# A graph layer and a mixture of experts on one core: shared layer, router and routing moved into the stage that finishes the nodes

## What was changed

`route` is gone. The shared layer, the router's choice, the slots and the scatter of row numbers run inside `finish_nodes`. The transposed rows stay in SBUF for five tiles (`x2T`) and are not stored; the residual stays in a ring of 11 tiles (`xin`) until the shared layer has been added, and is stored once. The choice of expert is made in batches of 8, 8, 8, 8, 8, 6 and 3 tiles; a row's place goes to a region of its expert of fixed size, since the counts of all experts are not known yet, and the experts' tiles find their region by a table (`trow_of`). The logits are computed transposed and turned back. VectorE, not GpSimd, adds `beta` and `bs2`. PSUM has one buffer for each of the transposed rows, the up-projection and the down-projection. The first bank's weights are loaded into the part of `acc` that has been read. All loops of `finish_nodes`, `experts` and `combine` are unrolled; `combine` gathers into 26 buffers by indices in place, where it copied them through six small buffers.

Taken out (parts):

```diff
...
-                    act.dma_start(x2T_d[bass.ts(n * S + j, P), :], x2T[:, j % 2]).then_inc(x2T_stored[j], 16)
...
-                    sp.dma_start(xT[:, j], x2T_d[tile, :]).then_inc(xT_in[j], 16)
...
-                    sp.dma_start(ix[:, j:j + 1], perm[:, bass.ds(n * S + j, 1)]).then_inc(ix_in[j], 16)
...
-                    sp.dma_start(ix[:, s:s + 1], slot[:, bass.ds(t, 1), 1]).then_inc(ix_in[s], 16)
...
```

Put in (parts; the lists `steps([(lag, work), ...])` give the order of the work in an engine's queue, and how many tiles each piece lags):

```diff
+REGION = (NE - 1) * NT + ET
...
+    SH = 3
+    R, Z, XR = 3, 8 + SH, SH + 2
+    BATCHES = (8, 8, 8, 8, 8, 6, 3)
...
+        psY = ps(c, "psYF", [P, 2, D])
+        psX = ps(c, "psXF", [P, 1, D])
+        psU = ps(c, "psUF", [P, 1, D])
+        psD = ps(c, "psDF", [P, 1, D])
+        psS = ps(c, "psSF", [P, 1, D])
...
+                def load(t):
+                    if t >= R:
+                        sp.wait_ge(hT_turned, t - R + 1)
+                    sp.dma_start(xp[:, t % R], xp_d[t * P:(t + 1) * P, :]).then_inc(xp_in[t % R], 16)
+                def load_x(t):
+                    if t >= Z:
+                        sp.wait_ge(z_stored[t % Z], 16 * (t // Z))
+                    if t == NT - 1:
                         sp.wait_ge(x_zero, 1)
...
+                        sp.dma_start(xin[0:LAST, t % Z], a["x"][t * P:N, :]).then_inc(x_in[t % Z], 16)
                     else:
...
+                        sp.dma_start(xin[:, t % Z], a["x"][t * P:(t + 1) * P, :]).then_inc(x_in[t % Z], 16)
+                def store_z(t):
+                    sp.wait_ge(z_ready, t + 1)
+                    sp.dma_start(z_d[t * P:(t + 1) * P, :], xin[:, t % Z]).then_inc(z_stored[t % Z], 16)
+                def load_expert(t):
+                    for e in range(NE):
+                        if region_of(e) == t:
+                            sp.wait_ge(heads_added, (t + 1) * H)
+                            load_weights(sp, "sp", e)
+                steps([(0, load), (2, load_x), (5, load_expert), (7 + SH, store_z)])
...
+                def deviation_out(t):
+                    pool.wait_ge(ve_ready, 2 * t + 1)
+                    nc.gpsimd.tensor_tensor(rstd[:, t % 2, 0:1], ve[:, t % 2, 0:1], halfneg[:], ALU.pow).then_inc(rstd_ready, 1)
+                def deviation_res(t):
+                    pool.wait_ge(ve_ready, 2 * t + 2)
+                    nc.gpsimd.tensor_tensor(rstd[:, t % 2, 1:2], ve[:, t % 2, 1:2], halfneg[:], ALU.pow).then_inc(rstd_ready, 1)
+                    pool.wait_ge(rstd_ready, 3 * t + 2)
+                    nc.gpsimd.tensor_scalar(nmr[:, t % 2:t % 2 + 1], mv[:, t % 2, 1, 0:1], -1.0, rstd[:, t % 2, 1:2],
+                                            ALU.mult, ALU.mult).then_inc(rstd_ready, 1)
+                def scatter(t):
+                    if t == 0:
+                        pool.wait_ge(filled, 16)
+                    k, first, _ = batch_at(t)
+                    if t == first:
+                        pool.wait_ge(idx_ready, k + 1)
+                    for b in range(2):
+                        pool.indirect_dma_start(perm_d, bass.IndirectOffsetOnAxis(ap=sci[:, 2 * t + b:2 * t + b + 1], axis=0),
+                                                toki[:, t:t + 1], None, bounds_check=2 * REGION * P - 1,
+                                                oob_is_err=False).then_inc(scattered, 16)
+                steps([(2, clear_last), (3, deviation_out), (3, deviation_res), (7 + XB, scatter)])
+                pool.wait_ge(scattered, 2 * NT * 16)
...
+                def stats(which, t, rows):
+                    nc.vector.bn_stats(st[:, t % 2, which], rows).then_inc(st_ready, 1)
+                    dve.wait_ge(st_ready, 2 * t + which + 1)
+                    nc.vector.bn_aggr(mv[:, t % 2, which], st[:, t % 2, which]).then_inc(mv_ready, 1)
+                    dve.wait_ge(mv_ready, 2 * t + which + 1)
+                    nc.vector.tensor_scalar_add(ve[:, t % 2, which:which + 1], mv[:, t % 2, which, 1:2], EPS).then_inc(ve_ready, 1)
+                def stats_out(t):
+                    dve.wait_ge(y_summed, t + 1)
+                    stats(LN_OUT, t, psY[:, t % 2])
+                def add_beta(t):
+                    dve.wait_ge(x_in[t % Z], 16 * (t // Z + 1))
+                    nc.vector.tensor_tensor(xin[:, t % Z], xin[:, t % Z], row["beta"][:], ALU.add).then_inc(beta_added, 1)
+                def residual(t):
+                    if t:
+                        dve.wait_ge(x1_ready, t)
+                    nc.vector.scalar_tensor_tensor(y[:], psY[:, t % 2], mv[:, t % 2, LN_OUT, 0:1], row["gamma"][:],
+                                                   ALU.subtract, ALU.mult).then_inc(y_centred, 1)
+                    dve.wait_ge(y_centred, t + 1)
+                    dve.wait_ge(beta_added, t + 1)
+                    dve.wait_ge(rstd_ready, 3 * t + 1)
+                    nc.vector.scalar_tensor_tensor(xin[:, t % Z], y[:], rstd[:, t % 2, 0:1], xin[:, t % Z],
+                                                   ALU.mult, ALU.add).then_inc(x1_ready, 1)
+                    dve.wait_ge(x1_ready, t + 1)
+                    stats(LN_RES, t, xin[:, t % Z])
+                def add_shared(t):
+                    dve.wait_ge(down_summed, t + 1)
+                    if t:
+                        dve.wait_ge(z_ready, t)
+                    nc.vector.tensor_tensor(ys[:], psD[:, 0], row["bs2"][:], ALU.add).then_inc(ys_ready, 1)
+                    dve.wait_ge(ys_ready, t + 1)
+                    dve.wait_ge(xl_ready, t + 1)
+                    nc.vector.tensor_tensor(xin[:, t % Z], xin[:, t % Z], ys[:], ALU.add).then_inc(z_ready, 1)
+                banks = "p t (b e) -> p (t b) e"
...
+                def place(t):
+                    if not ends_batch(t):
+                        return
+                    k, first, m = batch_at(t)
+                    pairs = slice(2 * first, 2 * (t + 1))
+                    counts = psD[:, 0, 0:m * B2].rearrange("p (t e) -> p t e", e=B2)
+                    row_of = where[:, 0:2 * m].rearrange("p (t b) -> p t b", b=2)
+                    dve.wait_ge(counted, k + 1)
+                    nc.vector.tensor_tensor(at[:, 0:m], counts, oh[:, 0:m], ALU.mult).then_inc(count_seen, 1)
+                    dve.wait_ge(count_seen, k + 1)
+                    link(nc.vector.tensor_reduce(posf[:, pairs], at[:, 0:m].rearrange(banks, b=2), AX_X, ALU.add))
+                    link(nc.vector.scalar_tensor_tensor(where[:, 0:2 * m], low[:, 0:2 * m], float(NT * P), posf[:, pairs], ALU.mult, ALU.add))
+                    link(nc.vector.tensor_tensor(row_of, row_of, first_row[:].unsqueeze(1).to_broadcast([P, m, 2]), ALU.add))
+                    if t == NT - 1:
+                        link(nc.vector.tensor_scalar(where[:, 2 * m - 2:2 * m], where[:, 2 * m - 2:2 * m], far[:, 0:1], None, ALU.add))
+                    nc.vector.tensor_copy(sci[:, pairs], where[:, 0:2 * m]).then_inc(idx_ready, 1)
+                    link(nc.vector.tensor_reduce(part[:], oh[:, 0:m].rearrange("p t e -> p e t"), AX_X, ALU.add))
+                    link(nc.vector.tensor_tensor(run[:], run[:], part[:], ALU.add))
+                    nc.vector.tensor_copy(runb[:], run[:]).then_inc(batch_done, 1)
+                    dve.wait_ge(ex_ready, k + 1)
+                    link(nc.vector.tensor_reduce(gate[:, pairs], ex[:, 0:m].rearrange(banks, b=2), AX_X, ALU.add))
+                    link(nc.vector.reciprocal(gate[:, pairs], gate[:, pairs]))
+                    nc.vector.scalar_tensor_tensor(gate[:, pairs], posf[:, pairs], float(CAP), gate[:, pairs], ALU.is_le, ALU.mult).then_inc(gate_ready, 1)
+                    dve.wait_ge(gate_ready, k + 1)
+                    dve.wait_ge(idx_ready, k + 1)
...
+                steps([(3, stats_out), (0, heads), (2, add_beta), (3, residual), (6, choose), (6 + SH, add_shared), (7, place)])
...
+                def turn_rows(t):
+                    pe.wait_ge(xl_ready, t + 1)
+                    if t:
+                        pe.wait_ge(lgT_ready, t)
+                    turn(psX[:, 0], xl[:, t % 3]).then_inc(xl_turned, 1)
+                def router(t):
+                    pe.wait_ge(x2T_ready, t + 1)
                     for k in range(KD):
...
+                        last = nc.tensor.matmul(psX[0:B2, 0, 0:P], wr[:, k], x2T[:, t % XR, k * P:(k + 1) * P],
                                                 start=(k == 0), stop=(k == KD - 1))
...
+                    last.then_inc(lgT_summed, 1)
+                def up(t):
+                    if t:
+                        pe.wait_ge(hs_ready, 2 * t)
+                    for f in range(FF // P):
+                        for k in range(KD):
+                            last = nc.tensor.matmul(psU[:, 0, f * P:(f + 1) * P], ws1[:, k, f * P:(f + 1) * P],
+                                                    x2T[:, t % XR, k * P:(k + 1) * P], start=(k == 0), stop=(k == KD - 1))
+                    last.then_inc(up_summed, 1)
+                def turn_logits(t):
+                    k, first, _ = batch_at(t)
```

(260 more changed lines are left out.)

876 lines of the change are left out of this document (274 added, 602 removed).

## The program it belongs to

```python
x = x + gnn(layernorm(x), edges)            # ends in: y = h @ W_out.T + b_out; layernorm(y) * gamma + beta
x2 = layernorm(x)
y = gelu(x2 @ Ws1 + bs1) @ Ws2 + bs2        # shared layer, 512 -> 256 -> 512
for Wr, br, W1, b1, W2, b2 in (bank_sp, bank_fq):
    probs = softmax(x2 @ Wr + br)           # 8 experts
    expert = argmax(probs); gate = max(probs)
    pos = place of the row among the rows of its expert; keep = pos < 5120
    out = gelu(x2 @ W1[expert] + b1[expert]) @ W2[expert] + b2[expert]
    y = y + out * gate * keep
x = x + y
```

## The kernel as it stood

| what | value |
|---|---|
| median of three runs | 3383.32 us (3382.74 to 3384.64) |
| span of the profiled execution | 3376.6 us |
| finish_nodes | 2092 to 2439 us |
| route | 2440 to 2791 us |
| experts | 2792 to 3259 us |
| combine | 3263 to 3377 us |

### One profiled run, no edit

One profiled execution on the slowest core, in us unless ns is written; L12 is line 12 of the kernel. 1 busy time (PEld: TensorE's weight loads), 2 busy tenths in 40 slices (PEclk: granted clock), 3 DMA queues, 4 the chain that ended last, 5 costly groups with the idle time before them and its releaser, 6 DMA issues. The chain is left out here.

```text
span 3376.6 us, 53332 instructions
## 1 busy us (share of the span) xinstructions
PE 2564.4 (76%) x11413; PEld 1607.4 (48%) x11414; DVE 2397.2 (71%) x7176; ACT 1430.6 (42%) x3022; POOL 1978.5 (59%) x2075
## 2 busy tenths in 40 slices
PE   6975666650499999989999896999776658999960
PEld 2435555540255555555555553455454436666640
DVE  5867999997898888888998887899641112334544
ACT  0116888830355555555555553566421112222210
POOL 5865777740377777777777774788533222223435
PEclk9996777775699999999999999999887879999985
DMA  3433444411277777777777776455467876546868
GB/s 110 133 103 109 113 113 116 117 35 1 63 207 207 208 208 208 208 208 207 207 208 207 208 208 186 159 207 209 155 171 153 152 128 196 186 129 188 257 204 283
DMA packets 383990, 563.53 MB, mean 167 GB/s; under 512 B 185139, under 2 KB 198931, under 8 KB 383922
## 3 DMA queue, kind: packets, MB, share of 16 engines
q0 software_dynamic: 106464, 300.15, 31.7%
q1 hardware_dynamic: 226100, 182.03, 21.2%
q10 hardware_dynamic: 51378, 80.82, 7.0%
HBM read 454.91 MB, written 107.96 MB: 167 GB/s over the span
## 5 line engine op out<-in xcount | busy, mean ns | idle before, releaser
L872 PE MATMUL psO<-g,onehot 128*128 128x512 f32 x1856 | 1014.1, 634 | 121.3 <-DVE g L824 75.8
L788 POOL DMA_INDIRECT g<-xp_d,ix x928 | 891.1, 960 | 284.7 <-issue 198.0
L860 ACT ACTIVATE g<-g,x 128x128 f32<-128x128 f32 x1856 | 637.7, 394 | 557.2 <-DVE dl L814 329.5
L874 PEld LDWEIGHTS psS<-x,onehot 128*128 128x128 f32 x1856 | 353.8, 191 | 445.8 <-issue 445.8
L824 DVE TENSOR_SCALAR g<-g,x 128x128 f32<-128x128 f32 x1856 | 462.4, 309 | 80.6 <-DMA g<-xp_d,ix 72.1
L495 POOL DMA_INDIRECT gs<-as_d,ixC x348 | 331.5, 953 | 111.6 <-issue 105.8
L556 PE MATMUL psV<-t,loT 128*128 128x196 bf16 x1740 | 251.8, 322 | 166.6 <-DVE sel L526 146.2
L872 PEld LDWEIGHTS psO<-g,onehot 128*128 128x128 f32 x1856 | 280.1, 191 | 144.8 <-issue 123.7
L849 DVE TENSOR_TENSOR acc<-acc,psO 128x512 f32 x464 | 314.2, 677 | 28.2 <-issue 26.5
L556 PEld LDWEIGHTS psV<-t,loT 128*128 128x128 bf16 x1740 | 207.3, 127 | 201.3 <-DVE sel L526 166.5
L1489 POOL DMA_INDIRECT xr<-xl_d,ixH x112 | 106.0, 946 | 301.1 <-issue 159.5
(11 more groups left out here) (255 smaller groups left out, 3901.5 us busy)
## 6 DMA issues: line engine op xcount, KB each, us to landing
dlb<-dlb_d SPq DMA_DIRECT2D x58, 512.0 KB
y_d<-yH ACTq DMA_DIRECT2D x112, 256.0 KB, 2.2
rec<-z_d SPq DMA_DIRECT2D x89, 256.0 KB, 6.3
lob<-lob_d SPq DMA_DIRECT2D x58, 320.0 KB
g<-xp_d,ix POOLq DMA_INDIRECT x928, 3.7
xp_d<-xp ACTq DMA_DIRECT2D x49, 256.0 KB
xpF<-xp_d SPq DMA_DIRECT2D x49, 256.0 KB, 2.7
xl_d<-xlF SPq DMA_DIRECT2D x49, 256.0 KB, 2.0
```

Source lines behind the costliest of these rows:

```text
L788: pool.indirect_dma_start(g[:, s, k].rearrange("p h o -> p (h o)"), None, xp_d, bass.IndirectOffsetOnAxis(ap=ix[:, s, k:k + 1], axis=0)).t ...
L860: nc.scalar.activation(g[:, s, k, h], g[:, s, k, h], ACT.Copy, scale=x9[:, s, k, h:h + 1]).then_inc(scaled_act[s], 1)
L872: nc.tensor.matmul(psO[:, s % 4], onehot[:, s, k], g[:, s, k].rearrange("p h o -> p (h o)"), start=(k == 0), stop=(k == UT - 1))
L874: last = nc.tensor.matmul(psS[:, s % 4, 0:9], onehot[:, s, k], x9[:, s, k], start=(k == 0), stop=(k == UT - 1))
```

## On the chip

The kernel now needs 3.1% less time.

The changed kernel takes 3285.47 us (median of 4; 3281.26 to 3285.90), the kernel before 3383.98 us on the same chip (median of 4): a ratio of 0.9694, 95% interval 0.9674 to 0.9714, or 98.5 us less. The profiled executions differ by 3376.6 - 3284.2 = 92.4 us.

| stretch | before | after | difference |
|---|---|---|---|
| 2092 us to the experts' first gather | to 2793.3 | to 2726.0 | -67.3 |
| first gather to the last matmul | 466 us (to 3259) | 466 us (to 3192) | 0 |
| last matmul to the end | 117.6 us | 92.3 us | -25.3 |

The account below looks back on a forecast made before the run. The prediction took TensorE's work to bound the merged stage and DMA to limit combine. It summed 3383 - 130 (merged stage) - 12 (combine) = 3241 us but said 3248 us, range 3195 to 3325.

Parts of the forecast that it names:

- That the rows stay in SBUF saves the time: Merged stage: keeping the transposed rows in SBUF leaves TensorE's work and little waiting; saving about 130 us.
- The merged stage was to take 566 us: Finishing, shared layer and routing merged: 566 us against 698, a saving of about 130.
- the full steps: Merged stage: 41 steps take 435 us, each 10.0 us of TensorE work plus an estimated 0.6 us for ScalarE.
- The start: Merged stage: 18 us, besides 16 filling and draining steps of 5 to 6 us, about 88 us.
- The drain: End of the merged stage: its draining steps, counted among 16 filling and draining steps of 5 to 6 us.
- the tail: End of the merged stage: the last scatters and barriers, 25 us.
- its own sum of 3241 us: Whole kernel: 3383 - 130 (merged stage) - 12 (combine) = 3241 us, though 3248 was forecast.
- TensorE as the bound: Merged stage: should pay TensorE's work and little waiting, 10.0 us a tile.
- VectorE near 8 us a tile: Merged stage: VectorE stays near 8 us a tile without GpSimd's large additions beside it, with batched routing.
- The experts' stage unchanged: Experts' stage: TensorE busy throughout, so unrolling gives nothing, 0 to 5 us at its start.
- Combine was to gain 12 us: Combine: loses its index copies, but DMA engines already 86% busy at 269 GB/s, so only 12 us.
- The slower side: Merged stage: in-order queues of three engines stretch steps to 14 us, costing 140 us; kernel 3390 us; slower 0.04.

## Review

### Why the prediction was right, and where it missed

The forecast was 3248 us (3195 to 3325), faster; the time is 3285.47 us.

**The main cause** of the gain is that the shared layer no longer has a stage of its own, in which TensorE waited for transfers. There TensorE was busy 219 of 340 us; leaving out only the reload of the transposed rows made the kernel before 75.8 us faster, with the wait passed on to the residual's reload (113.3 us). In the merged stage the transfers have TensorE's 11.1 us a tile to hide behind. TensorE's busy time over both parts hardly changed (518.65 us before, 525.90 after), and its idle time went from 181 to 108 us: with the 7 us more of busy time, that is about the 67.3 of the profiles' 92.4 us that lie ahead of the experts. The other 25.3 us come from combine, after the last matmul.

**Why the transfers were late in the separate stage** stays open between two causes. The DMA engines were busy 0.74 of it, and 0.88 without the rows' reload. But the queue that loads rows and residual also waited 210.0 us there for the residual of six tiles before to be stored, a loop through six buffers, and the merged stage, with the rows' store and reload put back into it, moved as much (157 GB/s against 155) at a share of 0.60. Deeper buffers in the separate stage were not tried. Nor were the unrolled loops of the merged stage, or the additions moved off GpSimd, tried by themselves.

**That the rows stay in SBUF saves the time** was the prediction's reason, and it falls. With the store and the reload of the rows put back inside the merged stage, the experts began at 2720.9 us, and at 2721.1 us in a kernel run beside it without them (3282.68 and 3283.70 us in all, the second with some 3 us more in combine from its six gather buffers). The rows' traffic costs nothing once TensorE's finishing work runs beside it. The residual stays in SBUF too now; its reload was not put back.

**The merged stage was to take 566 us** and took 634. This is the step that failed, a term mis-sized: the number and length of the full steps, in which TensorE has both the finishing work and the shared layer to do. I had 41 of 10.6 us, 435 us. There are 43, from the first up-projection at 2171.2 us to the last projection at 2662.5 us, of 11.4 us on average, 491 us; the two more are about 21 us of the difference, the length about 35. The work of one step was right, 10.1 us for 10.0 forecast, and so was what TensorE waits for, ScalarE; but it waits 1.02 us where I had put 0.6. And a step with a batch in it is longer (the projections around one begin at 2510.84 and 2523.98 us, 13.1 us apart): ScalarE loads a table for exp in front of the normalisation (1.28 us), and the counting matmuls wait 1.10 us for VectorE. The start took 79 us to the first up-projection where I had 18 and eight steps of 5.5, 62 us: over it the clock was 0.78, and one projection of eight matmuls took 5.3 us where at the full clock it takes 3.70. The drain took 35 us (44 forecast), the tail 28 (25). The sum of the misses is 56 + 17 - 9 + 3 = 67 us (68 before rounding). The forecast also stood 7 us above its own sum of 3241 us, with no term for them.

**TensorE as the bound, and VectorE near 8 us a tile,** held: in 12 us of the steady part TensorE was busy 10.98 and VectorE 8.04; over the 499 us of the steady part VectorE's 299.83 us are some 6.9 us a step. Taking the additions of `beta` and `bs2` off GpSimd probably helped it: the residual addition of 128 x 512 took 1,659 ns beside them and an addition of the same shape takes 692 ns now. The Trainium skill, "GPSIMD Engine Reference", section "1. Specifications", says that GpSimd's SBUF interfaces are shared with VectorE, with contention for VectorE's instructions of two SBUF inputs; the traces agree, though no run here isolates it.

**The experts' stage unchanged** held: 466 us before and after.

**Combine was to gain 12 us** and gained 25. I took a DMA share of 0.86 at 269 GB/s for nearly full. It was not: the stage now moves 345 GB/s at 0.94. What held it was a loop of index copy and gather through six buffers. With six buffers alone the stretch from the last matmul to the end took 94.8 us, with the copies alone 95.3, with both 113, against 92.3 with neither and 117.6 before. So losing the copies or having 26 buffers would each have brought most of the gain alone; the forecast named only the copies. The 13 us that combine gained beyond the forecast took back part of the merged stage's miss.

**The slower side,** steps of 14 us by the queues of three engines, came true only in small: seven of the steps have a batch, the traced one 13.1 us long.

### What to carry to other kernels

Before counting what removed traffic saves, ask what sets the pace of the stage in which it runs: the same reload cost 76 us in a stage that waited for its transfers and next to nothing in one paced by TensorE. Merging the two kinds of stage gives back a part of the first one's idle time, here 67 us against 121; filling, draining and the wait at each hand-over take from it. Count the steps, and take that wait from the engine with most work between two groups of matmuls, here ScalarE. A busy share of the DMA engines is no ceiling: look at GB/s, and at whether the chain of waits goes round through a ring of buffers.

### What the runs showed of the hardware

- The same busy share stands for very different rates: 0.88 for 164 GB/s in the shared-layer stage without the reload (loads, stores, weights and scatters of 4 bytes mixed), 0.94 for 345 GB/s in combine. Which of these transfers makes it slow was not tried.
- A copy of one column of 128 indices from SBUF to SBUF landed in 4.2 us in the median, 3.1 at least, with gathers of 256 KB beside it and six buffers; issued far ahead with 26 buffers, in 6.8 us in the median.
- GpSimd issued a gather of 128 rows about every 1.25 us (0.95 us and 0.30 us between two), so 58 gathers are 73 of combine's 92 us.
